# Two layers, a spectral block and a triangle product: TensorE gets unread products in seven of its waits per batch

## The chip, the cores and the metric

The kernel runs on one core of a Trainium2 chip. The time is device microseconds (us) of one execution. Three executions of the kernel before took 895.13, 895.52 and 898.33 us, the median is 895.52 us.

## The reference, cut to what matters

All tensors are float32. `x` is (2, 128, 128, 128); the two batches go through the same work one after the other.

```python
def reference(x, ...):
    x = x + _L0_conv_ref(_gn(x), ...)      # layer 0
    x = x + _L1_conv_ref(_gn(x), ...)      # layer 1

def _gn(v, G=32, eps=1e-5):                # group norm over (H, W, C/G)
    ...
    return ((g - m) / jnp.sqrt(s + eps)).reshape(v.shape)

def _L0_conv_ref(x, ...):                  # 128 tokens of 128x128 per batch
    tok_n = instance_norm(tokens, norm1_w, norm1_b)
    k, q, v = (fno_layer(tok_n, ...) for each of the three)
    scores = jnp.einsum('bati,basi->bats', qh, kh) / np.sqrt(kh.shape[-1])
    attn = jnp.einsum('bats,basi->bati', jax.nn.softmax(scores, axis=-1), vh)
    attn = fno_layer(attn, p_wr, p_wi, p_bias, p_sw, p_sb, (H, W))
    attn = instance_norm(attn + tokens, attn_norm_w, attn_norm_b)
    h0 = instance_norm(attn, norm2_w, norm2_b)
    h1 = fno_layer(h0, mix_wr[0], ..., norm=True, act=True)
    h2 = fno_layer(h1, mix_wr[1], ..., norm=True)
    return instance_norm(h2, mon_w, mon_b) + attn

def fno_layer(x, wr, wi, bias, sw, sb, out_hw, norm=False, act=False):
    skip = jnp.einsum('bihw,oi->bohw', x, sw) + sb
    xf = spectral_conv(x, wr, wi, bias, out_hw)   # rfft2, mix low modes, irfft2
    if norm: xf = instance_norm(xf)
    y = xf + skip
    return jax.nn.gelu(y, approximate=False) if act else y

def _L1_conv_ref(x, ...):
    a = jax.nn.sigmoid((x @ Wa1 + ba1) * (x @ Wa2 + ba2))
    b = jax.nn.sigmoid((x @ Wb1 + bb1) * (x @ Wb2 + bb2))
    g = jax.nn.sigmoid(x @ Wg + bg)
    z = jnp.einsum('bikc,bkjc->bijc', a, b)
    return g * (_ln(z, ln2_g, ln2_b) @ Wz + bz)
```

## The kernel before, in words

Each engine has its own program, written out by hand, and the engines meet only at semaphores. TensorE's and SyncE's programs are unrolled over the two batches; ScalarE, VectorE and GpSimd run a hardware loop over them. An image of one batch is 128 partitions by 16,384 columns and is worked on in 32 tiles of 512 columns (`TILES`), four tiles to a group (`GROUPS` is 8). Of the eight PSUM banks four (`bank_a`) are handed on by the semaphores `act_full` and `act_done`, four (`bank_v`) by `vec_full` and `vec_done`. Every use of a bank is a unit with a number: `AU` numbers those of the `bank_a` chain, `VU` those of the `bank_v` chain, and the bank is the unit's number modulo 4. `free(b, n)` is the value at which the user of the same bank four units back has been read out; `emptied(b, n)` is the value at which unit n itself has been. Who empties a bank is fixed tile by tile and may be ScalarE or VectorE in either chain.

The order of the work in a batch, with the lines that matter here:

1. The tokens are transformed along one axis (matmuls L532) with sums of squares beside (L521), scaled and transformed along the other (L576, L580), transposed, and the attention is computed on low modes only (L600 to L721). ScalarE's first work of a batch are the squares of the tokens (L1029) and the read-outs of the first transforms (L1036). ScalarE reaches them after its last wait of the batch before, which is for VectorE's last product.
2. The projected attention plus the tokens, "y": for each group, 16 small products `low_modes` (L477) and four full ones (L509). VectorE scales a tile out of PSUM (L1579, L1583), ScalarE squares it with a sum (L1113).
3. The norm of y. VectorE and ScalarE turn the sums into a scale: a chain of operations of one column each and two square roots. VectorE writes `diag` (L1616), and TensorE, which waits for it, spreads the scale to rows (L750, then L754).
4. The first mixing layer, `mix(0)`: VectorE forms products of modes (L1639, L1649), TensorE adds them up through a permutation or the identity (L765), with the variance (L775) and the inverse transform (L438, L454) behind it. Then the GELU pass with its forward transform (L493, L790, L812, L826, L845, L856), `mix(1)` with the same lines, and the second layer's tiles, "p2" (L477, L493).
5. The second norm: VectorE's statistics (L1599) of the p2 tiles run behind ScalarE's read-outs, then a square root, then for each tile VectorE adds the residual (L1709), TensorE transposes it (L883, unit "x2t"), ScalarE copies it out of PSUM, for every other tile with a squared copy for the sum (L1171 to L1177), and VectorE takes statistics of the others (L1713).
6. The group norm of layer 1: from the statistics (L1719) TensorE averages over a group (L890), VectorE and ScalarE form the scale, and TensorE computes the bias (L894, L895) as soon as L1727 is done.
7. The products for a and b, unit "abx": per four tiles, four matmuls for the first factor (L904) and four for the second (L915); ScalarE adds the bias to the first (L1188), VectorE multiplies (L1746), ScalarE takes the sigmoid (L1192), TensorE transposes (L924). L911 between the first two computes the bias of the gates.
8. z (L933, L941), its norm, and the gates `gates()` (L951, L956), of which 12 tiles (`LEAD`) run ahead.
9. The last stage, `for k in range(GROUPS)`: eight matmuls for four tiles of the output (L981, unit "zz", in `bank_a`), and for k below 5 four more tiles of gates (in `bank_v`). ScalarE takes the gates' sigmoid (L1237), VectorE multiplies (L1779), and the residual is added by GpSimd for two tiles of three (L1256) and by VectorE for the third (L1784). Group k of L981 waits until VectorE has emptied group k-1. SyncE stores the output in eight pieces as the additions finish. With k 5, 6 and 7 no gates stand beside L981.

`mm` is the plain matmul. A float32 matmul of the program shows as two MATMUL and two LDWEIGHTS instructions in the profile.

Of the kernel before, what the change touches and what calls it, by code (L numbers as in the profile page):

```python
# [41 lines left out]
TILES = HW // TILE  # L42
# [68 lines left out]


LEAD = 12


def features(za, u):
# [4 lines left out]
class Units:  # L121
# [9 lines left out]
    def __call__(self, name, k=0):  # L131
# [3 lines left out]
AU = Units([("st1", 32), ("st2", 8), ("xft", 4), ("xct", 2), ("rh", 4), ("wh", 4), ("pta", 1), ("whb", 2), ("ptb", 1), ("whc", 2), ("inv0", 8), ("y", 16),  # L135
            ("inv1", 8), ("p1", 32), ("zh", 4), ("inv2", 8), ("p2", 16),
            ("x2t", 32), ("abx", 8), ("af", 4), ("lead", 8), ("znt", 4), ("zz", 32)])
VU = Units([("s2", 1), ("s2w", 1), ("s1t", 1), ("group", 2), ("s2t", 1), ("rows_gn", 1), ("xft", 4), ("sbc", 1), ("gram", 1), ("rh", 4), ("sc", 2), ("wh", 8), ("u", 2), ("bsum", 1), ("fy", 4), ("inv0", 16), ("mean", 1), ("y", 16),
            ("rows", 2), ("turned", 4), ("o0", 2), ("var0", 1), ("inv1", 16), ("zh", 4), ("hc", 2), ("hm", 4), ("o1", 2), ("var1", 1),
            ("inv2", 16), ("p2", 16), ("gn2", 1), ("bias", 2), ("ab", 16), ("z", 4), ("lead", 4), ("gate", TILES - LEAD)])  # L140

# [30 lines left out]
def group_unit(name, n, j):  # L172

    return (VU if n % 2 else AU)(name, 4 * (n // 2) + j)
# [64 lines left out]
def build(nc, x, const, places, cols, vec, proj, kernels_dram, out):  # L239
    ctx = ExitStack()  # L240
    with ctx:
# [10 lines left out]
        def K(name):  # L252
            return cst[:, CONST[name]]
# [7 lines left out]
        ident, ones = K("ident"), K("ones")  # L261
        inv1, f2h = K("inv1"), K("f2h")
# [51 lines left out]
        def A(n):  # L314
            return banks_a[n % 4]

        def V(n):
            return banks_v[n % 4]
# [8 lines left out]
        act_full, act_done = sig("act_full", AU.n), sig("act_done", AU.n)  # L327
        vec_full, vec_done = sig("vec_full", VU.n), sig("vec_done", VU.n)
# [84 lines left out]
        def _(pe):  # L413
            mm, tr = nc.tensor.matmul, nc.tensor.transpose

            pe.wait_ge(cst_in.sem, 16)
            for b in range(BATCH):
                def inverse(k, coef):

                    def claim(u, y):  # L420

                        if u < 2:
                            pe.wait_ge(vec_done.sem, vec_done.free(b, turn_unit(k, u) + 2))
                        elif y:
                            pe.wait_ge(vec_done.sem, vec_done.free(b, turn_unit(k, u)))
                        else:
                            pe.wait_ge(act_done.sem, act_done.emptied(b, AU(f"inv{k}", u - 2)))

                    for u in range(4):
                        claim(u, 0)  # L430
                        if u > 1:
                            claim(u, 1)
                        for i in range(2):
                            c = 2 * u + i
                            for y, bank in enumerate(turn_banks(k, u)):
                                rows, at = slice(64 * y, 64 * y + 64), 256 * (c > 0)
                                table = K("inv1z") if k > 0 and c == 0 else inv1[:, at:at + 256]
                                last = mm(bank[:, 256 * i:256 * i + 256], coef[rows, N * c:N * c + N],  # L438
                                          table[rows, :], start=True, stop=True)
                                if i and y:  # L440
                                    last.then_inc(vec_full.sem, 3 if u % 2 else 1)
                                elif i:
                                    last.then_inc(act_full.sem, 1)
                    pe.wait_ge(act_done.sem, act_done.emptied(b, AU(f"inv{k}", 3)))
                    pe.wait_ge(vec_done.sem, vec_done.emptied(b, turn_unit(k, 3)))
                    if k == 0:
                        pe.wait_ge(dc_set.sem, dc_set.at(b, 1))
                    for q in range(8):
                        u = 4 + q // 2
                        bank = turn_banks(k, u)[q % 2]  # L450
                        if u > 4:
                            claim(u, q % 2)
                        for j in range(4):
                            last = tr(bank[:, N * j:N * j + N], row_modes(za, 4 * q + j), ident)  # L454
                        if q % 2:
                            last.then_inc(vec_full.sem, 3 if u % 2 else 1)
                        else:
                            last.then_inc(act_full.sem, 1)
# [284 lines left out]
                        mm(V(m)[:, 0:1], fy[0:1, 0:N], ones[0:1, 0:1], start=True, stop=True).then_inc(vec_full.sem, 1)  # L743


                for k, at in enumerate((slice(0, N), slice(N, 2 * N))):
                    n = VU("rows", k)
                    pe.wait_ge(rows_ready.sem, rows_ready.at(b, k + 1))
                    pe.wait_ge(vec_done.sem, vec_done.free(b, n))
                    mm(V(n)[:, at], ones, diag[:, at], start=True, stop=True).then_inc(vec_full.sem, 1)  # L750
# [123 lines left out]
                        layer_tiles(2, A, group_unit("p2", n, 0), act_done, act_full, W("skip")[:, 2 * N:3 * N], big2, n, True)  # L874


                for g in range(TILES):
                    n = AU("x2t", g)
                    pe.wait_ge(x2_ready.sem, x2_ready.at(b, g + 1))
                    pe.wait_ge(act_done.sem, act_done.free(b, n))  # L880
                    for j in range(4):
                        at = TILE * g + N * j
                        last = tr(A(n)[:, N * j:N * j + N], big2[:, at:at + N], ident)  # L883
                    last.then_inc(act_full.sem, 1)


                n = VU("gn2")
                pe.wait_ge(gn2_ready.sem, gn2_ready.at(b, 1))
                pe.wait_ge(vec_done.sem, vec_done.free(b, n))
                mm(V(n)[:, 0:2], K("quad"), sm[:, 40:42], start=True, stop=True).then_inc(vec_full.sem, 1)  # L890
                n = VU("bias")
                pe.wait_ge(w2_ready.sem, w2_ready.at(b, 1))
                pe.wait_ge(vec_done.sem, vec_done.free(b, n))
# [80 lines left out]


                for k in range(GROUPS):
                    pe.wait_ge(act_done.sem, act_done.free(b, AU("zz", 4 * k + 3)))
                    for e in range(2):
                        for g in range(4 * k, 4 * k + 4):
                            quarter = 32 * (g % 4)  # L980
                            last = mm(A(AU("zz", g))[:, 256 * e:256 * e + 256], znt[quarter:quarter + 32, 2 * k + e, :],  # L981
                                      wzs[quarter:quarter + 32, :], start=True, stop=True)
                            if e:
                                last.then_inc(act_full.sem, 1)
                    if k < (TILES - LEAD) // 4:
                        gates(V, VU("gate", 4 * k), vec_done, vec_full, LEAD // 4 + k)

# [939 lines left out]
```

## Time and profile before

| | |
|---|---|
| median of three executions | 895.52 us |
| the profiled execution's own time | 891.33 us |
| its span | 889.6 us |
| mean granted TensorE clock | 0.934 of full speed |
| TensorE matmul busy | 759.6 us (85%) |
| VectorE busy | 535.9 us (60%) |
| ScalarE busy | 451.2 us (51%) |
| GpSimd busy | 77.4 us (9%) |

The profile is of one execution. The span runs from the first to the last record; the execution's own time is 1.7 us longer, for what lies around it. Busy time of TensorE is counted from modelled ends of pipelined matmuls. The granted clock is 1.00 for 2.4 GHz and 0.50 for 1.2 GHz; a value between is a mean over a stretch in which it changed.

### The profile page before, as it was taken

The page shows a single profiled execution, that of the slowest core. Times are in us where ns is not written, and L with a number is a line of the kernel's source. Part 1 is how long each engine was busy: PE and PEld are TensorE (multiplying, and loading weights), DVE is VectorE, ACT ScalarE, POOL GpSimd, SP SyncE. Part 2 cuts the span into 40 slices and gives each one's busy share as a digit, 9 for nine tenths or more (in the row PEclk, how much of TensorE's full clock was granted, in tenths as well). Part 3 has the DMA queues.
Part 4 walks back from the last instruction along what each step waited for, and adds up shares of the span by engine and source line. Part 5 has one row for each costly group of instructions (what it writes and reads, how often), then busy time and mean ns, then how long its engine had stood idle before and what let it go on. Part 6 is the DMA issues. An engine that isn't in the chain of part 4 may idle for free.

```text
span 889.6 us, 18558 instructions
## 1 busy us (share of the span) xinstructions
PE 759.6 (85%) x7220; PEld 527.6 (59%) x7220; DVE 535.9 (60%) x1004; ACT 451.2 (51%) x890; POOL 77.4 (9%) x64
## 2 busy tenths in 40 slices
PE   6999999798979955999699999997798886768992
PEld 5858774355655543387577678653566553535782
DVE  4653546666746798574700634558477559956765
ACT  5853426335622776454277342552556138954640
POOL 0000000001100000005710000000011000000166
PEclk9999999799997988999899999997999899979996
DMA  9892000006940000014478800000099100000044
GB/s 253 247 427 101 1 1 1 1 1 119 180 84 1 15 1 1 0 49 143 201 236 309 357 1 2 1 2 0 9 175 176 23 1 2 1 1 1 1 178 201
DMA packets 41579, 77.99 MB, mean 88 GB/s; under 512 B 1424, under 2 KB 34448, under 8 KB 35088
## 3 DMA queue, kind: packets, MB, share of 16 engines
q1 hardware_dynamic: 39184, 59.99, 18.6%
q0 software_dynamic: 2304, 16.78, 10.4%
q8 instruction: 58, 0.95, 0.4%
q14 instruction: 33, 0.27, 0.1%
HBM read 56.58 MB, written 20.19 MB: 86 GB/s over the span
## 4 chain that ended last, share of the span: by engine, by line
PE 58%; issue 24%; DVE 10%; POOL 3%; ACT 3%; DMA 1%; SPq 0%; POOLq 0%; DVEq 0%; ACTq 0%
PE bank_a L532 6%; PE bank_v L765 4%; PE bank_v L790 3%; PE bank_v L509 3%; PE bank_v L683 3%; PE bank_a L477 3%; POOL big L1256 3%; PE bank_v L438 3%; PE bank_v L956 3%; PE bank_a L509 2%; PE bank_a L493 2%; PE bank_v L454 2%; DVE big L1709 2%; DVE bn L1599 2%; PE bank_v L521 2%
## 5 line engine op out<-in xcount | busy, mean ns | idle before, releaser
L1256 POOL TENSOR_TENSOR big<-big 128x512 f32<-128x512 f32 x44 | 63.1, 1461 | 336.7 <-DVE big L1779 336.7
L883 PE MATMUL bank_a<-cst,big 128*128 128x128 f32 x256 | 42.4, 299 | 27.9 <-DVE big L1709 27.5
L1779 DVE TENSOR_TENSOR big<-bank_a,big 128x512 f32<-128x512 f32 x64 | 40.9, 684 | 37.4 <-PE bank_a L981 37.4
L1138 ACT ACTIVATE big<-bank_a,gs 128x512 f32<-128x512 f32 x64 | 38.8, 689 | 34.1 <-PE bank_a L493 34.1
L1672 DVE COPY h1w<-bank_v 128x512 f32<-128x512 f32 x64 | 41.3, 687 | 23.3 <-PE bank_v L790 23.3
L1249 POOL DMA_DIRECT2D big<-x x16 | 14.0, 876 | 470.8 <-DVE big L1678 470.8
L883 PEld LDWEIGHTS bank_a<-cst,big 128*128 128x128 f32 x256 | 29.7, 150 | 41.9 <-DVE big L1709 41.7
L1113 ACT ACTIVATE za<-big 128x512 f32<-128x512 f32 x64 | 40.3, 630 | 27.0 <-DVE big L1583 13.0
L956 PEld LDWEIGHTS bank_v<-wgs,big 128*128 128x128 f32 x384 | 43.8, 192 | 9.1 <-issue 9.1
L956 PE MATMUL bank_v<-wgs,big 128*128 128x128 f32 x384 | 46.1, 278 | 0.0
L1036 ACT ACTIVATE big<-bank_a 128x260 f32<-128x260 f32 x64 | 37.3, 636 | 14.6 <-PE bank_a L532 14.6
L1709 DVE SCALAR_TENSOR_TENSOR big<-big,sm 128x512 f32<-128x512 f32 x64 | 44.5, 742 | 0.3
L532 PE MATMUL bank_a<-cst,za 128*128 128x128 f32 x256 | 36.3, 304 | 6.8 <-DMA za<-x 6.0
L1599 DVE BATCH_NORM_STATS2 bn<-big 128x6 f32<-128x512 f32 x64 | 38.8, 678 | 5.2 <-ACT big L1162 5.1
L1125 ACT ACTIVATE zb<-bank_v 128x512 f32<-128x512 f32 x8 | 4.3, 594 | 73.9 <-PE bank_v L765 73.9
L532 PEld LDWEIGHTS bank_a<-cst,za 128*128 128x128 f32 x256 | 34.4, 217 | 12.5 <-issue 11.7
L1237 ACT ACTIVATE big<-bank_v 128x512 f32<-128x512 f32 x40 | 23.9, 597 | 34.9 <-PE bank_v L956 34.9
L790 PE MATMUL bank_v<-cst,big 128*128 128x128 f32 x256 | 37.1, 280 | 1.8 <-ACT big L1138 0.9
L532 PEld LDWEIGHTS bank_a<-cst,zb 128*128 128x128 f32 x256 | 29.9, 192 | 9.6 <-issue 7.3
L477 PE MATMUL bank_a<-cst,zb 32*128 32x128 f32 x768 | 28.2, 283 | 8.2 <-ACT big L1138 5.2
L532 PE MATMUL bank_a<-cst,zb 128*128 128x128 f32 x256 | 32.1, 278 | 3.3 <-ACT big L1036 2.1
L790 PEld LDWEIGHTS bank_v<-cst,big 128*128 128x128 f32 x256 | 27.1, 141 | 12.6 <-issue 7.1
(395 smaller groups left out, 1710.0 us busy)
## 6 DMA issues: line engine op xcount, KB each, us to landing
big<-x SPq DMA_DIRECT2D x16, 1024.0 KB, 19.1
big<-x POOLq DMA_DIRECT2D x16, 1024.0 KB, 8.1
out<-big SPq DMA_DIRECT2D x16, 1024.0 KB, 3.9
za<-x SPq DMA_DIRECT2D x16, 512.0 KB, 5.1
zb<-x SPq DMA_DIRECT2D x16, 512.0 KB, 5.0
head_tables<-big SPq DMA_DIRECT2D x1, 3328.0 KB, 30.3
big<-head_tables SPq DMA_DIRECT2D x1, 3328.0 KB, 12.8
col<-cols SPq DMA_DIRECT2D x1, 933.0 KB, 7.5
```

Of the source, the lines that this page charges most:

```text
L477: last = mm(banks(units + j)[:, N * s:N * s + N], zb[quarter, at:at + N], table[quarter, :], start=s == 0 and not ahead, stop=s == 3 and a ...
L509: mm(banks(units + j)[:, :], weights, image[:, TILE * g:TILE * g + TILE], start=False, stop=True, skip_group_check=True).then_inc(full.sem, 1)
L532: last = mm(A(n)[:, N * j:N * j + N], xh[q % 4][:, 4 * r + j, :], cst[:, 0:N], start=True, stop=True)
L790: last = tr(banks_v[g % 2][:, N * j:N * j + N], big2[:, at:at + N], ident)
L883: last = tr(A(n)[:, N * j:N * j + N], big2[:, at:at + N], ident)
L956: last = mm(banks(units + g % 4)[:, N * j:N * j + N], big1[:, at:at + N], wgs[:, :], start=False, stop=True, skip_group_check=True)
L1113: nc.scalar.activation(za[:, 1024 + TILE * (g % 4):1536 + TILE * (g % 4)], big1[:, TILE * g:TILE * g + TILE], ACT.Square, accum_out=bn[:, ...
L1256: tt(dst, dst, tile_rows(big1, g), ALU.add).then_inc(out_pool.sem, 1)
L1599: ins = v.bn_stats(bn[:, 6 * g:6 * g + 6], src[:, TILE * g:TILE * g + TILE])
L1672: v.tensor_copy(h1w[:, TILE * (k % 4):TILE * (k % 4) + TILE], banks_v[k % 2][:, :])\
L1709: stt(big2[:, at], big2[:, at], a2, big1[:, at], ALU.mult, ALU.add).then_inc(x2_ready.sem, 1)
L1779: tt(tile_rows(big1, k), A(n)[:, :].rearrange("p (e n) -> p e n", e=2), tile_rows(big1, k), ALU.mult)\
```

## The change

At seven places in each batch TensorE gets products into a PSUM bank that nobody reads: `keep_busy(bank, n)` issues n matmuls of the identity (128 by 128) with the table `inv1` (128 by 512). The next real use of the bank begins with a matmul that overwrites it.

- After the last y tile, ahead of the wait for L750: 5 products into a bank whose last y tile VectorE has emptied.
- After the last p2 tile, ahead of the transposes L883: 6 products.
- After the last L883, ahead of L890: 3 products; between L890 and L894: 2 more.
- In the last stage, ahead of L981 with k = 6 and with k = 7 (k above `LAST_GATES + 1`, which is 5): 3 products each, into a `bank_v` bank, behind a wait until the last gate's tile has been read out.

Ahead of each stands a wait that the bank is free. No other engine's program changes, and no other instruction of TensorE changes.

```diff
+LAST_GATES = (TILES - LEAD) // 4 - 1
...
             for b in range(BATCH):
+                def keep_busy(bank, n):
+
+                    for _ in range(n):
+                        mm(bank[:, :], ident, inv1[:, :], start=True, stop=True, skip_group_check=True)
...
+                pe.wait_ge(act_done.sem, act_done.emptied(b, group_unit("y", 6, 3)))
+                keep_busy(A(0), 5)
                 for k, at in enumerate((slice(0, N), slice(N, 2 * N))):
                     n = VU("rows", k)
                     pe.wait_ge(rows_ready.sem, rows_ready.at(b, k + 1))
...
+                pe.wait_ge(act_done.sem, act_done.free(b, AU("x2t")))
+                keep_busy(A(AU("x2t")), 6)
                 for g in range(TILES):
                     n = AU("x2t", g)
                     pe.wait_ge(x2_ready.sem, x2_ready.at(b, g + 1))
...
+                pe.wait_ge(act_done.sem, act_done.free(b, AU("abx")))
+                keep_busy(A(AU("abx")), 3)
                 n = VU("gn2")
                 pe.wait_ge(gn2_ready.sem, gn2_ready.at(b, 1))
                 pe.wait_ge(vec_done.sem, vec_done.free(b, n))
                 mm(V(n)[:, 0:2], K("quad"), sm[:, 40:42], start=True, stop=True).then_inc(vec_full.sem, 1)
+                keep_busy(A(AU("abx")), 2)
                 n = VU("bias")
                 pe.wait_ge(w2_ready.sem, w2_ready.at(b, 1))
...
                 for k in range(GROUPS):
+                    if k > LAST_GATES + 1:
+                        pe.wait_ge(vec_done.sem, vec_done.emptied(b, VU("gate", TILES - LEAD - 1)))
+                        keep_busy(V(VU("gate")), 3)
                     pe.wait_ge(act_done.sem, act_done.free(b, AU("zz", 4 * k + 3)))
```

## Rows read from the trace of the kernel before

**Rows 1.** The page: the granted clock in 40 slices, and the chain by line.
```profile
PEclk9999999799997988999899999997999899979996
PE bank_a L532 6%; PE bank_v L765 4%; PE bank_v L790 3%; PE bank_v L509 3%; PE bank_v L683 3%; PE bank_a L477 3%; POOL big L1256 3%; PE bank_v L438 3%; PE bank_v L956 3%; PE bank_a L509 2%; PE bank_a L493 2%; PE bank_v L454 2%; DVE big L1709 2%; DVE bn L1599 2%; PE bank_v L521 2%
```
**Rows 2.** Waits of TensorE: line, released by, us in total, times, longest.
```profile
PE bank_a L883 <- DVE big L1709: 27.5, 28, 6.3
PE bank_a L981 <- DVE big L1779: 12.8, 4, 3.2
PE bank_v L750 <- DVE diag L1616: 11.4, 2, 5.7
PE bank_v L890 <- DVE sm L1719: 5.4, 2, 2.7
PE bank_v L894 <- DVE sm L1727: 3.5, 2, 1.7
```
**Rows 3.** Stretches: length, busy of PE, PEld, DVE, ACT, POOL; clock; DMA.
```profile
164.70:170.40 5.70, 0.04 (x1) 0.00 (x0) 3.00 (x16) 3.32 (x7) 0.00 (x0) 0.84 0.00 0
170.40:178.70 8.30, 7.42 (x17) 4.56 (x18) 8.04 (x13) 0.00 (x0) 0.00 (x0) 0.50 0.00 0
322.20:347.40 25.20, 17.59 (x111) 11.48 (x111) 25.20 (x41) 24.74 (x72) 0.00 (x0) 1.00 0.00 1
354.00:359.70 5.70, 5.70 (x27) 1.52 (x31) 1.26 (x4) 0.69 (x1) 0.00 (x0) 0.50 0.01 3
379.20:383.60 4.40, 4.40 (x25) 4.40 (x26) 0.00 (x0) 2.28 (x4) 0.00 (x0) 0.61 0.00 0
...
791.20:796.60 5.40, 5.40 (x27) 1.49 (x30) 1.23 (x4) 0.69 (x1) 0.00 (x0) 0.50 0.01 3
```
**Rows 4.** Groups of instructions, TensorE, shapes apart: busy us, mean ns, idle before.
```profile
L750 PE MATMUL bank_v<-diag,cst 128*128 128x128 f32 x8 | 3.1, 501 | 11.4 <-DVE diag L1616 11.4
L607 PE MATMUL bank_v<-diag,cst 128*128 128x128 f32 x4 | 0.8, 275 | 0.0
```
**Rows 5.** Timeline, first norm and mix(0), batch 1: start us, us, instruction.
```profile
161.04 3.70 PE L509 MATMUL bank_v<-big,bt 128*128 128x512 f32 x8
...
183.50 3.60 PE L765 MATMUL bank_v<-za,cst 128*128 128x512 f32 x8
183.53 1.23 DVE L1649 TENSOR_TENSOR za<-za,zb 128x1024 f32<-128x1024 f32 x1
```
**Rows 6.** Timeline, group norm of layer 1 and the products behind it, batch 1.
```profile
353.10 0.59 PE L894 MATMUL bank_v<-sm,wabs 128*128 128x1 f32 x2 [1.74 <-DVE sm L1727]
354.05 1.93 PE L904 MATMUL bank_a<-big,wabs 128*32 128x512 f32 x8
360.73 1.03 PE L904 MATMUL bank_a<-big,wabs 128*32 128x512 f32 x8
360.83 1.28 ACT L1192 ACT_TABLE_LOAD   x1
362.12 0.63 ACT L1192 ACTIVATE zb<-zb 128x512 f32<-128x512 f32 x1
```
**Rows 7.** Timeline, end of batch 1 and start of batch 2.
```profile
436.81 1.15 PE L981 MATMUL bank_a<-wzs,zb 32*128 32x256 f32 x16 [3.16 <-DVE big L1779]
441.18 2.09 PE L981 MATMUL bank_a<-wzs,zb 32*128 32x256 f32 x16 [3.23 <-DVE big L1779]
443.29 1.89 DVE L1779 TENSOR_TENSOR big<-bank_a,big 128x512 f32<-128x512 f32 x3 [1.06 <-PE bank_a L981]
444.13 5.86 PE L532 MATMUL bank_a<-cst,za 128*128 128x128 f32 x32 [0.85 <-DVE big L1779]
452.11 2.02 PE L532 MATMUL bank_a<-cst,zb 128*128 128x128 f32 x16 [2.12 <-ACT big L1036]
```
**Rows 8.** Timeline, end of batch 2, GpSimd.
```profile
875.85 4.54 POOL L1256 TENSOR_TENSOR big<-big 128x512 f32<-128x512 f32 x3 [0.91 <-DVE big L1779]
881.10 4.16 POOL L1256 TENSOR_TENSOR big<-big 128x512 f32<-128x512 f32 x3 [0.71 <-DVE big L1779]
```

## The prediction, made before the kernel was run

> **What bounds the kernel now.** I read the page of the profile first, its clock line and the chain by line [rows 1]. The clock line shows 6, 7 or 8 tenths in nine of the forty slices, and in the chain no line has more than 6%: the end is set by a relay in which TensorE does most, so a stretch in which TensorE runs at 1.2 GHz counts only where TensorE is the one who is waited for. Then the waits of TensorE [rows 2]. They show what the change fills: 5.7 us before L750, 6.3 us before the first L883, 2.7 us before L890, 1.7 us before L894, 3.2 us before each of two L981 per batch. None of these waits gets shorter by having products in it; they end when VectorE is done. What can be won is only the clock behind them. So the third view is by stretches [rows 3]: in the first wait (164.7 to 170.4) the clock falls, and TensorE then works at 0.50 until 178.7; behind the group norm of layer 1 it works at 0.50 from 354.0 to 359.7, and in batch 2 from 791.2 to 796.6, without a gap in either.
>
> **What the products cost.** The nearest row for a 128x512 product with a 128x128 weight at full clock is L509: 8 instructions in 3.70 us [rows 5], 0.46 us each, 0.92 us per product of the program. Against the waits: 5 products 4.6 of 5.7 us; 6 products 5.5 of 6.3; 3 products 2.8 of 2.7 before L890; 2 products 1.8 of 1.7 before L894; 3 products 2.8 of 3.2 before each L981. Five of the seven end early. The two in the group norm end about when the wait does. The last ones' drain is in the 3.70, so 0.46 is a little high: between 0 and 0.2 us late each, and I take 0.1 us for each, 0.4 us over both batches. The added waits for a free bank are met: each bank's last tile was read out well before TensorE's last real product ended, or, for the gates, ScalarE needs only its last sigmoid and nothing in TensorE's queue behind it was due before VectorE's product. Of the other engines none has an instruction more.
>
> **First norm and mix(0).** L750 is waited for by VectorE directly. At the low clock its instructions show 501 ns, and the same shape in L607 shows 275 ns [rows 4]: about 0.25 us sooner, twice. In mix(0) VectorE's products pace L765. In batch 1 the last of them is ready at 183.53 + 1.23 = 184.76, and TensorE ends at 183.50 + 3.60 = 187.10 [rows 5], 2.34 us later, where four instructions at full clock need 4 x 0.46 = 1.85; so the backlog from the cold start costs 0.45 us. In batch 2 the clock came back sooner, and the same lag leaves 0.1 us. But L750 and L754 are few and narrow and TensorE has another gap before L765, so the clock may still fall once between 170 and 178. Bounds: 0 to 0.7 us a batch; I take 0.5, together 1.0 us.
>
> **Second norm.** The six products buy nothing. From 322.2 to 347.4 VectorE is busy 25.20 of 25.20 us, at a clock of 1.00, and TensorE 17.59 [rows 3]: the stage is paced by L1709 and L1713. The first transposes come about half a microsecond sooner, and ScalarE has caught up long before the end in either case. 0, bounds 0 and 0.4 us a batch. If the cover went (TensorE late by more than ScalarE can make up), it would cost the overrun; at 5.5 of 6.3 it doesn't.
>
> **Group norm and the products for a and b: the large term.** From L894 to the first sigmoid ScalarE needs 353.10 to 362.12, 9.0 us [rows 6]. Rebuilt at full clock: L894 and L895 end at 353.65 instead of 354.05; the first L904 takes 1.03 instead of 1.93, until 354.7; L911 0.4, until 355.1; L915 1.03, until 356.1; the second L904 adds its 0.86 to 357.0; ScalarE's bias read-out 0.69, then the table load 1.28 [rows 6] puts the sigmoid at 359.0. That is 3.1 us sooner. From the other side: the cold stretch is full of work for 5.7 us, half of which is 2.85, and 0.3 for the narrow products before it. Batch 2 has 5.4 us, so 2.7 + 0.3 = 3.0. Behind it the stage runs in step, so the start carries through. Together 6.1 us. What is late next is ScalarE with its table load, already in the sum. Bounds: 3.5 us for both (if another execution's clock comes back 1.3 us earlier in each batch anyway, and half of the rest is eaten by ScalarE) and 6.5.
>
> A place where the Trainium skill speaks against this. The trace first: through 25.2 us in which TensorE does nothing but the transposes L883, with 17.59 us busy, the clock is 1.00 [rows 3]. The Trainium skill, page "TensorE: Matmul & The Clock Gate", Part 4 on the PE-mode transpose, says that full clock does not engage for the transpose mode, as it isn't counted as TensorE being busy in the same way. By that rule the three products before L890 would meet a low clock and overrun; that is the slow rival below. The trace does not agree for these float32 transposes, so it gets little chance.
>
> **Last stage.** With k = 7, L981 takes 2.09 us at the low clock and 1.15 with k = 6 at the full one, and VectorE waits for it 1.06 us [rows 7]. Warm, VectorE starts 0.9 us sooner. In batch 2 GpSimd is busy until 875.85 + 4.54 = 880.39 and starts its last three at 881.10 [rows 8], so only 0.7 us reaches the end. In batch 1 the 0.9 us passes through VectorE's last product to ScalarE, whose first read-out of batch 2 releases L532 at 452.11 [rows 7].
>
> But there something is given back. The 32 instructions of L532 at 444.13 take 5.86 us cold, until 450.0, and the wait behind them is 2.1 us [rows 7]. Warm they take twice 2.02, start at 443.2 and end at 447.3, and the next L532 is released at 451.2. TensorE idles 3.9 us instead of 2.1, longer than the 3.2 us waits behind which the clock is lost now, and nobody fills this one. Behind it TensorE is the bound (L532 leads the chain [rows 1]). The shortest cold stretch in the rows is that from 379.2: (1.00 - 0.61) / 0.50 x 4.40 = 3.4 us, worth 1.7 us. So the boundary between the batches gives 0.9 - 1.7 = -0.8 us; bounds +0.9 (the clock holds) and -2.5 (a cold stretch of twice the length, less the gain). I take -0.8, and with 0.7 at the end the last stages are worth -0.1 us.
>
> **The sum.** 1.0 + 0 + 6.1 - 0.1 - 0.4 = 6.6 us. When the work shifts by microseconds, other dips fall differently; the one before z (clock 0.61 in the stretch from 379.2, 3.4 us cold and full of work [rows 3], worth 1.7 us) may go or stay in each batch, and so may those of mix(1). I give them +0.4 us net. That makes 7.0 us: 891.3 - 7.0 = 884.3 us for an execution like the profiled one. The profiled one is 4.2 us faster than the median of 895.52; I take the difference for dips that fall otherwise from one execution to the next, which the change doesn't cure beyond its own places, and put the same 7.0 us on the median: 888.5 us.
>
> **The rivals.**
> A, given back. The gains come at the named places, but the clock is lost in new places, as the sum has it only once: at the batch boundary with a stretch of twice the length (-1.7 more) and in front of z or in mix(1) one dip longer (-1.7). For it: six waits of one to two microseconds remain unfilled, and every shift moves them against the clock's falls. Against: the dips before z are at their worst already. 7.0 - 3.4 = 3.6 us: 892.
> B, it doesn't do what it says: the unread products don't hold the clock, or the two before L894 leave it to fall, and L904 starts at 0.50. For it: the weight is an identity, nearly all zeros. Against: the transposes L883 multiply by the same identity and the clock held [rows 3]. The 6.1 goes, 0.9 us of the rest stays: 894.6.
> C, more: both dips before z go (3.4 us) and the batch boundary keeps its clock (+1.7): 883.
> D, slower. The products meet a low clock when they start. By L904's ratio, 1.93 to 1.03 [rows 6], each program product takes 1.73 us. Then they overrun by 2.9, 4.1, 2.5, 1.7 and twice 2.0 us in each batch, 15 us, 30 in all: 925. It decides from the point where the clock ahead of a place is 0.50; a mere 0.1 us late each doesn't. For it only the rule on transposes; against it the clock of 1.00 from 322.2 to 347.4 [rows 3], and full-clock durations just ahead of the other places: L509 at 0.46 us an instruction [rows 5], L981 with k = 6 at 1.15 us [rows 7].
>
> **How the numbers follow.** The forecast case, 885 to 891, has 0.60; A 0.17; B 0.10; C 0.10; D 0.03. No change means within 0.5%, 4.5 us, about what a measurement of this kernel can tell; so faster is below 891.0. Faster: 0.57 of the forecast case, 0.02 of A, all of C: 0.69. Slower: D and a little of B: 0.04. The rest is 0.27. The range for 8 in 10 reaches from C's near side past A and stops short of B: 882.5 to 893.5 us.
>
> **What would show each step.** The clock at 1.00 from 348 on through L904 and L915, and the first sigmoid 6 us after L894 instead of 9: the large term. L750 at about 275 ns. L883 starting as long after L1709 as now, and the stage just as long. L890 and L894 starting within 0.2 us after L1719 and L1727. The last L981 at 1.15 us in both batches. After L532 in batch 2 a wait of about 4 us and a clock of 0.50 behind it: the give-back. The prediction is wrong if L904 still starts cold, or if it is warm and the sigmoid isn't sooner, or if several cold stretches turn up where there were none.

## The result, and the profile after

The changed kernel takes 884.79 us (median of 20 executions, 880.39 to 893.74); the kernel before, also run 20 times, takes 891.58 us (886.42 to 898.33). The ratio is 0.9945, with a 95% interval of 0.9922 to 0.9968: some 4.9 us less (0.55% of 891.58), between 2.9 and 7.0. The two medians divided by each other would give 0.9924, 6.8 us less. The ratios leave out executions more than 1.5% above the fastest of their own kernel: one of the change's 20 (893.74) and, of the runs below, two of e4's 12. Forecast were 888.5 us and 7.0 us less. The profiled executions are 7.65 us apart, 891.33 and 883.68 us, where the forecast for the second of them was 884.3.

The products stand in six waits of each batch, not seven: 5, 6, 3, 2, 3 and 3 of them, 22 in all.

The page after: the granted clock in 40 slices, and the start of the chain by line (the answer to [rows 1]).

```profile
PEclk9999999989998999999999999999999899999998
...
PE bank_a L539 6%; PE bank_v L774 4%; PE bank_v L799 3%; PE bank_v L516 3%; PE bank_v L690 3%; PE bank_a L484 3%; POOL big L1273 3%; PE bank_v L445 3%; PE bank_v L970 3%; PE bank_a L516 2%; PE bank_a L500 2%; PE bank_v L461 2%; DVE bn L1616 2%; PE bank_v L528 2%; DVE big L1726 2%
```

Nine slices stood below 9 tenths before, now four do, and the mean clock went from 0.934 to 0.969. The chain is made of the same lines. `keep_busy` is L423; TensorE's other lines have moved down by 7 to 17 (L750 is L759, L883 is L894, L890 is L903, L894 is L908, L904 is L918, L981 is L998, L532 is L539), those of VectorE, ScalarE and GpSimd by 17.

Waits of TensorE after: line, released by, us in total, times, longest (the answer to [rows 2]).

```profile
PE bank_a L894 <- DVE big L1726: 17.4, 28, 0.9
...
PE bank_a L539 <- ACT big L1053: 4.4, 1, 4.4
PE bank_v L759 <- DVE diag L1633: 2.8, 2, 1.4
PE bank_a L998 <- DVE big L1796: 1.7, 4, 0.5
```

The waits are full: 6.3 us ahead of the first transpose became 0.9, 5.7 ahead of L759 became 1.4, 3.2 ahead of L998 became 0.5, and those of the group norm (2.7 and 1.7 before) are gone. One wait is new, 4.4 us ahead of L539.

Stretches after, columns as in [rows 3]: the first norm, behind it, the second norm, the group norm, behind it, and then the start of batch 2 and the stretch behind the new wait.

```profile
167.00:172.80 5.80, 4.44 (x11) 1.69 (x9) 3.02 (x17) 3.32 (x7) 0.00 (x0) 1.00 0.00 0
172.80:181.40 8.60, 6.63 (x18) 3.78 (x19) 8.34 (x14) 0.00 (x0) 0.00 (x0) 0.60 0.00 0
315.40:321.70 6.30, 5.38 (x14) 2.14 (x12) 5.70 (x13) 2.86 (x6) 0.00 (x0) 1.00 0.00 0
350.40:355.90 5.50, 5.37 (x18) 2.36 (x16) 4.15 (x16) 1.13 (x4) 0.00 (x0) 1.00 0.00 0
355.90:361.40 5.50, 5.50 (x52) 1.70 (x51) 2.01 (x5) 2.68 (x4) 0.00 (x0) 1.00 0.00 0
446.30:450.60 4.30, 0.00 (x0) 0.00 (x0) 0.00 (x0) 2.90 (x4) 0.44 (x1) 1.00 0.61 250
450.60:454.10 3.50, 3.42 (x20) 3.23 (x24) 0.00 (x0) 3.50 (x6) 0.00 (x0) 0.56 0.42 126
```

In every filled wait shown here the clock is 1.00. Behind the group norm it now stays there (0.50 before, [rows 3]); behind the first norm it falls all the same (0.60); behind the new wait it falls to 0.50 (the mean of that stretch is 0.56).

Timeline after, group norm of layer 1, batch 1 (the answer to [rows 6]).

```profile
350.44 2.74 PE L423 MATMUL bank_a<-cst 128*128 128x512 f32 x6
...
353.09 0.16 DVE L1736 SCALAR_TENSOR_TENSOR sm<-sm 128x2 f32<-128x2 f32 x1
353.31 0.38 PE L903 MATMUL bank_v<-sm,cst 128*128 128x2 f32 x2
353.55 1.96 PE L423 MATMUL bank_a<-cst 128*128 128x512 f32 x4
355.22 0.15 DVE L1744 TENSOR_SCALAR sm<-sm 128x1 f32<-128x1 f32 x1
355.43 0.38 PE L908 MATMUL bank_v<-sm,wabs 128*128 128x1 f32 x2
355.97 1.07 PE L918 MATMUL bank_a<-big,wabs 128*32 128x512 f32 x8
360.08 1.28 ACT L1209 ACT_TABLE_LOAD   x1
361.38 0.63 ACT L1209 ACTIVATE zb<-zb 128x512 f32<-128x512 f32 x1
```

The products are over when L903 and L908 can go: each starts some 0.06 us after VectorE's L1736 and L1744 end. L918 takes 1.07 us instead of 1.93, and the sigmoid comes 5.95 us after L908 started (361.38 - 355.43), where it was 9.02 (362.12 - 353.10, [rows 6]).

Timeline after, the end of batch 1 and the start of batch 2 (the answer to [rows 7]).

```profile
437.13 2.84 PE L423 MATMUL bank_v<-cst 128*128 128x512 f32 x6
...
440.43 1.15 PE L998 MATMUL bank_a<-wzs,zb 32*128 32x256 f32 x16 [0.45 <-DVE big L1796]
...
442.43 3.81 PE L539 MATMUL bank_a<-cst,za 128*128 128x128 f32 x32 [0.86 <-DVE big L1796]
...
450.68 3.44 PE L539 MATMUL bank_a<-cst,zb 128*128 128x128 f32 x16 [4.44 <-ACT big L1053]
454.04 1.24 PE L528 MATMUL bank_v<-h1w,cst 128*32 128x512 f32 x8
455.21 2.05 PE L539 MATMUL bank_a<-cst,zb 128*128 128x128 f32 x16
```

The last L998 is fast (1.15 us, 2.09 before), the 32 instructions of L539 take 3.81 us instead of 5.86, TensorE then waits 4.44 us instead of 2.12, and the next 16 take 3.44 us where they took 2.02.

To see where the time went I took, in both traces, the start of the same instruction at the end of each stage, and the difference of the two from one stage to the next (after less before; a minus is a gain):

| step | batch 1 | batch 2 |
|---|---|---|
| start of batch 1 to the attention (not a place of the change: +0.7 because an input landed later, +1.5 from a clock dip at 14.1) | +2.26 | |
| first transforms of batch 2, behind the new wait | | +1.65 |
| first norm, and mix(0)'s products | 0.00, +0.10 | 0.00, 0.00 |
| second norm | 0.00 | 0.00 |
| group norm to the first sigmoid | -3.29 | -3.16 |
| last stage to VectorE's last product | -0.75 | -0.76 |
| places that nobody touched (attention, centre transform, mix(1)) | 0 | -0.93, -1.66, -1.27 |

Together -7.8, and some +0.2 of small ones make the 7.6 between the two spans. The places of the change and the start of batch 2 hold 6.2 of it; the rest is what fell otherwise elsewhere, clock dips and the 0.7 us of the input.

### The profile page after: what moved, and what is told of

Same layout as the page of the kernel before. It is cut to its first block, busy times and chain, and to the rows that moved or that the text cites. A ratio compares the mean times of both kernels' runs of the same rounds, so it can differ in the third digit from the quotient of the medians.

```text
span 882.0 us, 18734 instructions
## 1 busy us (share of the span) xinstructions
PE 785.5 (89%) x7308; PEld 532.7 (60%) x7308; DVE 535.9 (61%) x1004; ACT 452.1 (51%) x890; POOL 77.2 (9%) x64
## 4 chain that ended last, share of the span: by engine, by line
PE 59%; issue 23%; DVE 10%; POOL 3%; ACT 3%; DMA 1%; SPq 0%; POOLq 0%; DVEq 0%; ACTq 0%
PE bank_a L539 6%; PE bank_v L774 4%; PE bank_v L799 3%; PE bank_v L516 3%; PE bank_v L690 3%; PE bank_a L484 3%; POOL big L1273 3%; PE bank_v L445 3%; PE bank_v L970 3%; PE bank_a L516 2%; PE bank_a L500 2%; PE bank_v L461 2%; DVE bn L1616 2%; PE bank_v L528 2%; DVE big L1726 2%
## 5 line engine op out<-in xcount | busy, mean ns | idle before, releaser
L894 PE MATMUL bank_a<-cst,big 128*128 128x128 f32 x256 | 42.0, 287 | 17.6 <-DVE big L1726 17.4
L894 PEld LDWEIGHTS bank_a<-cst,big 128*128 128x128 f32 x256 | 26.8, 141 | 34.0 <-DVE big L1726 34.0
L539 PE MATMUL bank_a<-cst,zb 128*128 128x128 f32 x256 | 35.0, 295 | 6.7 <-ACT big L1053 4.4
L539 PEld LDWEIGHTS bank_a<-cst,zb 128*128 128x128 f32 x256 | 32.7, 207 | 13.1 <-issue 10.6
L539 PE MATMUL bank_a<-cst,za 128*128 128x128 f32 x256 | 33.9, 290 | 6.8 <-DMA za<-x 6.0
L539 PEld LDWEIGHTS bank_a<-cst,za 128*128 128x128 f32 x256 | 31.9, 204 | 12.2 <-issue 12.2
```

The source lines that it names most:

```text
L539: last = mm(A(n)[:, N * j:N * j + N], xh[q % 4][:, 4 * r + j, :], cst[:, 0:N], start=True, stop=True)
```

## The experiments

All are edits of the changed kernel; every ratio is to the kernel before on the same chip, with its 95% interval. In none of them is a part of the computation left out, the extra products are unread. The clock dips behind some of TensorE's waits, not behind the same ones in every trace, and a run has one trace for its 6 to 12 executions. So a single trace is read by the step that the edit touches, and the traces of the other runs show whether that step comes out so without the edit too. Where a step is given for a run, it is against the trace of the kernel before, unless the text says otherwise.

**Only the group norm's products** (e1_gn_only).

```diff
-                keep_busy(A(0), 5)
...
-                keep_busy(A(AU("x2t")), 6)
...
-                        keep_busy(V(VU("gate")), 3)
```

(with the waits ahead of them)

> Only the five products of layer 1's group norm (3 before L890, 2 before L894); those of the norms of y and p2 and of the last stage are left out. Theory G (the gain is the clock behind the group norm): from L894 to the first sigmoid 5.9 us instead of 9.0 in each batch, so 6.2 us faster than before, ratio 0.993, as fast as the whole change or up to 1 us slower. Rival R (the gain is spread over the places, the last stage gives 1.5 and the first norm 1): 3.5 us faster at most, ratio 0.996.

Measured: 885.59 us, ratio 0.9944 (0.9916 to 0.9972), the same as the whole change. Stretches of this kernel, the group norm and what follows it:

```profile
347.00:352.00 5.00, 4.27 (x17) 2.11 (x16) 4.16 (x12) 2.21 (x6) 0.00 (x0) 1.00 0.00 0
352.00:360.00 8.00, 7.92 (x58) 2.55 (x56) 3.45 (x12) 3.54 (x6) 0.00 (x0) 1.00 0.01 2
```

The clock holds, the step to the sigmoid is 3.30 and 3.16 us shorter, the first transforms of batch 2 lose nothing (0.00) and the last stage gains nothing (-0.02 in batch 1, and 0.5 longer than before in batch 2). So the five program products in two waits of each batch carry the whole measured gain, within the width of the intervals.

**All but those** (e2_without_gn).

```diff
-                keep_busy(A(AU("abx")), 3)
...
-                keep_busy(A(AU("abx")), 2)
```

> The whole change without the five products of the group norm. Theory G: the stretch from L894 to the first sigmoid stays at 9.0 us in both batches; the norms' products move nothing; the last stage gives 0.75 us at the end of each batch and a cold stretch at the start of batch 2 takes 1.6 back: within 1 us of before, ratio 0.999 to 1.001. Rival R: 2.5 us faster, ratio 0.997.

Measured: 890.82 us, ratio 0.9998 (0.9969 to 1.0026). The same stretch and its first products and table load, in this kernel:

```profile
348.40:355.00 6.60, 6.30 (x30) 2.35 (x34) 1.88 (x8) 0.69 (x1) 0.00 (x0) 0.52 0.00 0
```

```profile
349.64 1.93 PE L915 MATMUL bank_a<-big,wabs 128*32 128x512 f32 x8
...
356.17 1.28 ACT L1206 ACT_TABLE_LOAD   x1
```

The 1.93 us are those of [rows 6]: cold again, and that step gains only 0.47 and 0.45 us. The last stage gains 0.76 in each batch and batch 2's start gives back 1.74. Over its 12 executions the mean clock is 0.961, above e1's 0.943, and the kernel is 5 us slower than e1: the clock that the other products bring back is spent in the waits themselves or on work that others pace, or is lost again at the start of batch 2.

**Without the first two norms' products** (e3_gn_and_last).

```diff
-                keep_busy(A(0), 5)
...
-                keep_busy(A(AU("x2t")), 6)
```

> The change without the products behind y (5) and behind p2 (6). If they are worth nothing, as the two traces say (L1616 to the mixed modes 16.2 us in all four cases): the time of the whole change, ratio 0.993 to 0.995. If the 1.0 us of the first norm and mix(0) exists on the average, as forecast: 1.0 us slower than the whole change.

Measured: 888.0 us, ratio 0.9952 (0.9924 to 0.9981). The give-back is there (+2.24), and in this trace further dips fell in mix(0) (+0.80) and the inverse behind it (+2.96). The medians of e1, e3 and the change lie within 3.2 us and their intervals overlap; what the norms' products are worth can't be told from nothing here.

**The group norm's products doubled** (e5_gn_double), the question being what an overrun costs.

```diff
-                keep_busy(A(AU("abx")), 3)
+                keep_busy(A(AU("abx")), 6)
...
-                keep_busy(A(AU("abx")), 2)
+                keep_busy(A(AU("abx")), 4)
```

(and only these, as in e1)

> Only the group norm's products, and twice as many: 6 before L890 and 4 before L894. Theory: the length of the products has to fit the wait; 5.4 us against a wait of 2.7 and 3.6 against 1.9 end 2.7 and 1.8 us late, 9.0 us in two batches, while the clock's 6.2 us stay. Sum 3 us slower than before, ratio 1.003, and in the trace the stretch from L1716 of before to the first sigmoid 1.3 us longer than before (11.4) in each batch. Rival (late products are absorbed by ScalarE's table load and the read-outs): as fast as with 3 and 2, ratio 0.994.

Measured: 895.44 us, ratio 1.0053 (1.002 to 1.0087). Timeline of this kernel, the same place as above:

```profile
348.12 5.32 PE L423 MATMUL bank_a<-cst 128*128 128x512 f32 x12
353.27 0.28 PE L899 MATMUL bank_v<-sm,cst 128*128 128x2 f32 x2
353.41 3.68 PE L423 MATMUL bank_a<-cst 128*128 128x512 f32 x8
356.93 0.28 PE L904 MATMUL bank_v<-sm,wabs 128*128 128x1 f32 x2
357.36 1.06 PE L914 MATMUL bank_a<-big,wabs 128*32 128x512 f32 x8
```

L899 and L904 now start behind the products and not behind VectorE. From VectorE's statistics to the table load it is 11.79 us in both batches, where it was 8.08 in e1 and 11.37 before: 3.7 us a batch for 5 program products more. Those five last 4.3 us by the rows (5.32 - 2.74 and 3.68 - 1.96); the rest was still free in the waits. Expected were 1.3 us a batch more than before, and it is 0.42: the ratio came out near the expected 1.003 without the step doing so. The 7.4 us of both batches stand against 9.9 between the medians of e5 and e1 (which ran on different chips) and 5.0 between their profiled executions; what makes up the difference is not shown. With a warm clock (L914 takes 1.06 us), then, the overrun alone eats the gain: this is the line between filling a wait and stretching it.

**The new wait filled** (e4_gap_filled).

```diff
+                        if b > 0 and q == 2 and r == 0:
+                            keep_busy(V(VU("s2")), 4)
                         pe.wait_ge(act_done.sem, act_done.free(b, n))
```

> The whole change, and four more products at the start of batch 2, between the first 32 instructions of the first transform and the next 16, where TensorE waits 4.4 us for ScalarE. Theory: the cold stretch behind this wait (451.0 to 454.4 in the trace of the changed kernel) goes, the next 16 instructions take 2.0 us instead of 3.4, and it is 1.6 us faster than the change, ratio to before 0.9925. Rival (ScalarE sets the pace there, or the products of 3.7 us end late): no faster than the change.

Measured: 886.26 us, ratio 0.993 (0.9892 to 0.9967), not to be told from the change by time. Timeline of this kernel, start of batch 2:

```profile
443.14 3.60 PE L423 MATMUL bank_v<-cst 128*128 128x512 f32 x8
447.66 2.05 PE L541 MATMUL bank_a<-cst,zb 128*128 128x128 f32 x16 [0.92 <-ACT big L1055]
...
458.12 2.05 PE L541 MATMUL bank_a<-cst,zb 128*128 128x128 f32 x16 [0.67 <-DMA zb<-x]
```

The L541 behind the wait takes 2.05 us (3.44 in the change): the clock held. The step still gives back 0.95 instead of 1.65 us, because a few transforms further on the next wait is for the input from DRAM (0.67 us, the last line). In its profiled execution other dips cost 1.57 us in the attention and 4.23 in batch 2's mix(0); a gain of 0.7 is too small to be seen beside such dips.

**The new wait and the two waits ahead of z** (e6_gap_and_z): e4, and

```diff
+                        if k == 9:
+                            pe.wait_ge(act_done.sem, act_done.free(b, AU("af")))
+                            keep_busy(A(AU("af")), 1)
                         pe.wait_ge(ab_ready.sem, ab_ready.at(b, k - 1))
...
+                keep_busy(A(AU("af")), 1)
                 pe.wait_ge(vec_done.sem, vec_done.emptied(b, abt_unit(7)))
```

> The whole change, four products in the wait at the start of batch 2, and in each batch one product before the last transpose L924 and one before L933, where TensorE waits 1.0 and 1.4 us and the clock falls ahead of z in every trace so far (6 traces, 12 batches). Theory: the cold 3.4 us over L933 and L941 go, from the first L1195 to L1757 4.6 us becomes about 3, so 3 us faster than the change in two batches besides the boundary's 0.7: ratio to before 0.990. Rival: L933 and L941 are not what z waits for, or one product of 0.9 us is too little to hold the clock: ratio 0.994.

Measured: 881.29 us, ratio 0.989 (0.9842 to 0.9939). A stretch of this kernel, ahead of z in batch 1, and one in batch 2's last stage:

```profile
373.60:379.70 6.10, 5.47 (x36) 3.82 (x35) 3.35 (x4) 2.63 (x5) 0.00 (x0) 1.00 0.00 1
...
834.40:841.20 6.80, 6.80 (x34) 6.12 (x29) 3.39 (x5) 1.79 (x3) 4.17 (x3) 0.50 0.23 95
```

The dip ahead of z is gone in both batches, 1.64 and 1.65 us for two program products each, what the forecast had priced it at (1.7). It is gone in all eight batches of the four traces with these products (e6, e8, e9, e10). Of the 18 batches in the nine other traces 15 have it; the three without it are both of e7 and one of e5, so it can also go by a shift alone. The last stage of batch 2 lost 2.47 us to a dip that was not there before: cold for 6.8 us, TensorE busy for all of them. Batch 1 lost 5.6 us to dips in mix(0), the inverse behind it and the first GELU tiles, where nothing was edited.

**mix(0) and mix(1) filled** (e7_mix_filled): the change, and five single products in each batch, one ahead of the first L765 and one ahead of L775 in each mixing layer, and one ahead of L866.

```diff
+                        if k == 0:
+                            keep_busy(A(0), 1)
                         pe.wait_ge(mixed.sem, mixed.at(b, 6 * layer + k + 1))
...
+                    keep_busy(A(0), 1)
                     for k in range(CH):
...
+                keep_busy(A(0), 1)
                 n = VU("hm", 3)
```

> The whole change, and single products in three more waits: before the first L765 of each mixing layer (waits of 1.6 and 1.2 us), before L775 (0.8 us), and before L866 (0.8 us). Theory from the traces: the step over L438 and L454 of mix(1) varies by up to 2.9 us between traces, with the clock at 0.50 there or not, and that over mix(0) by 0.4; held warm, mix(1) ends 1 to 2 us sooner on the average and mix(0) 0.3: 2 to 4 us faster than the change in two batches, ratio 0.991. Rival: each product is late by 0.1 to 0.2 us and the narrow L775 lets the clock fall all the same: no faster, ratio 0.994 to 0.995.

Measured: 882.63 us, ratio 0.990 (0.9862 to 0.9938), and the eight executions lie between 881.3 and 883.6, where the change's twenty spread over 13 us. mix(1) and its inverse take 2.95 and 1.33 us less; all four traces with these products (e7 to e10) show 2.8 to 3.0 and 1.3, and of the others some show a gain there and some don't. mix(0), however, was not saved. Timeline of this kernel behind the first norm, and the first product of z:

```profile
173.17 2.07 PE L423 MATMUL bank_a<-cst 128*128 128x512 f32 x2 [1.08 <-DVE gs L1686]
175.03 6.39 PE L776 MATMUL bank_v<-zb,cst 128*128 128x512 f32 x12
...
374.00 1.97 PE L951 MATMUL bank_a<-cst,za 128*128 128x128 f32 x16 [1.36 <-DVE za L1773]
```

The added product itself meets the low clock (1.04 us an instruction, against 0.46 warm) and ends after VectorE's first product was ready. It also doesn't stand in the wait: in `mix` the wait for the free bank comes first, `keep_busy` behind it, and the row shows the wait, for L1686's read-out, ahead of the added product (1.08 us; 1.84 in e8 and e9). A product ahead of that wait was not tried. By the first GELU tiles 1.9 and 2.2 us are lost against before; e8, e9 and e10 lose 1.6 to 2.6 us there in each batch, the change and e11 at most 0.1. In seven of the eight batches of e7 to e10 some 1.3 to 1.5 of it are a dip at the first GELU tiles, behind a wait of 2.6 us for ScalarE. A product put behind the wait, where the clock has already fallen, is an overrun.

z is warm here in both batches (L951 takes 1.97 us, 2.85 in the change), though its waits are unfilled (1.36 us in the last line). In its place the clock falls behind the first gates, which costs 1.6 us in each batch.

**Both together** (e8_all_filled): e6 and e7.

> The two before together. If the fillings add up: 5 to 7 us faster than the change, ratio to before 0.987. If they shift the same loss from place to place: as the better of the two, 0.991.

Measured: 881.33 us (880.09 to 883.26), ratio 0.989 (0.9847 to 0.9933), no better than either alone. The dips moved again: what z gained (1.62 and 1.63 us) was lost behind a wait of 1.34 us ahead of the first gates (1.6 in each batch, which leaves the last stage 0.83 and 0.88 longer where it had gained 0.76), and the start of batch 2's attention lost 2.09.

**Both without the norms' products** (e10_no_norm_products): e8 less the five and the six.

```diff
-                keep_busy(A(0), 5)
...
-                keep_busy(A(AU("x2t")), 6)
```

> The kernel with all waits filled, less the five products behind y and the six behind p2. If these two are worthless (the waits behind them are paced by VectorE): as fast as with them, ratio to before 0.989 to 0.990, 3 to 4 us faster than the change. If mix(0) needs a warm start now that a product stands ahead of its L765: 1 us slower than with them, 0.991.

Measured: 881.44 us, ratio 0.9907 (0.9875 to 0.9939). The same as e8 within the intervals: the eleven program products per batch ahead of the first two norms can go.

**The two places that e8 lost** (e9_rest_filled): e8, and

```diff
+                if b > 0:
+                    pe.wait_ge(act_done.sem, act_done.free(b, AU("st2")))
+                    keep_busy(A(AU("st2")), 1)
...
+                pe.wait_ge(vec_done.sem, vec_done.free(b, VU("gate")))
+                keep_busy(V(VU("gate")), 1)
                 pe.wait_ge(act_done.sem, act_done.emptied(b, AU("znt", 3)))
```

> All waits filled, and two more products: one ahead of L547 in batch 2 (the clock fell behind it in the last trace and cost 2.1 us over L576) and one ahead of the first L981 of each batch (a wait of 1.3 us; the clock fell behind it in three traces of the filled kernels, for up to 2.5 us). If both hold the clock: 1 to 3 us faster than with all waits filled, ratio to before 0.986. Rival: what is narrow or short stays below what holds the clock, and each product adds 0.1 us: 0.989, no difference.

Measured: 878.42 us (876.59 to 881.80), ratio 0.9866 (0.9829 to 0.9903): the fastest of all by median, 1.34% below the kernel before. Its interval overlaps those of e8 and e10, so what the last two products add is not shown by the time. Its clock line, and its z stage and first gates:

```profile
PEclk9999999999999999999999999998999999999998
```

```profile
374.54 1.02 PE L423 MATMUL bank_a<-cst 128*128 128x512 f32 x2
376.09 1.97 PE L960 MATMUL bank_a<-cst,za 128*128 128x128 f32 x16 [0.53 <-DVE za L1784]
...
397.73 1.02 PE L423 MATMUL bank_v<-cst 128*128 128x512 f32 x2
399.24 1.15 PE L1013 MATMUL bank_a<-wzs,zb 32*128 32x256 f32 x16 [0.48 <-ACT zb L1264]
```

Two slices of forty are left below 9 tenths. One product ahead of the first gates is enough for L1013 at 1.15 us, and the last stage gains its 0.76 us again in both batches: the 1.6 us at the gates are won back. The other product, in batch 2, does less: behind it the clock still falls, for 3.4 us (6.8 in e8), and the attention still loses 0.7 us.

**The change once more** (e11_change_again), on the chip of e9 and e10.

> The changed kernel as it is, once more, beside the two others on the same chip: 5 to 6 us faster than before, ratio 0.9945, executions spread over 10 us or more as in the first series (880.4 to 893.7).

Measured: 884.49 us (881.47 to 891.01), ratio 0.9945 (0.9913 to 0.9976). The ratio of the result comes again. Its interval and that of e9, beside which it ran, don't overlap.

## Why the prediction came out as it did

The time lay in the range and the change was faster, as forecast. The steps, one by one:

- **Group norm and the products for a and b, 3.1 and 3.0 us: right.** 3.29 and 3.16 measured, shown by the timeline after and by e1 and e2, which have it and lack it. The surplus of 0.2 is that VectorE's L1744 itself came 0.21 sooner, since L903 takes 0.38 us at full clock.
- **First norm and mix(0), 1.0 us together: wrong.** It gave 0.00 and, with mix(0)'s products, +0.10 and 0.00. The step that failed reads "L750 is waited for by VectorE directly". Timeline before, VectorE behind L750, and after, the same place:

```profile
171.07 0.28 DVE L1621 TENSOR_SCALAR m1s<-col,sm 128x128 f32<-128x128 f32 x1
...
171.28 1.22 DVE L1625 TENSOR_TENSOR za<-big,bank_v 128x1024 f32<-128x1024 f32 x1
```

```profile
172.84 0.49 PE L759 MATMUL bank_v<-diag,cst 128*128 128x128 f32 x2 [1.41 <-DVE diag L1633]
...
173.48 0.28 DVE L1638 TENSOR_SCALAR m1s<-col,sm 128x128 f32<-128x128 f32 x1
173.67 1.21 DVE L1642 TENSOR_TENSOR za<-big,bank_v 128x1024 f32<-128x1024 f32 x1
...
176.73 5.56 PE L774 MATMUL bank_v<-zb,cst 128*128 128x512 f32 x7 [1.64 <-DVE gs L1682]
```

  VectorE starts its product 0.21 and 0.19 us after the start of its own m1s operation, without idle time in either trace: L750's result was there. A faster L750 shortens nothing. And the second half of the term, the backlog in mix(0), came back because the clock fell after the filled wait. Two stretches after, in which it falls:

```profile
172.80:174.60 1.80, 1.47 (x11) 1.28 (x11) 1.70 (x6) 0.00 (x0) 0.00 (x0) 0.99 0.00 0
174.60:181.40 6.80, 5.16 (x9) 2.50 (x9) 6.64 (x9) 0.00 (x0) 0.00 (x0) 0.50 0.00 0
```

  It is at 0.50 from 1.8 us behind the end of the wait until 181.4, 8.6 us behind the start of L759; before, it came back 8.3 us behind the start of L750 (178.7). And the seven instructions of L774 from 176.73 take 5.56 us, 0.79 each. e7 shows that a product put just ahead of them comes too late. The forecast had named this fall as possible and still priced it at 0.5 a batch; it was the lower bound, 0. L759 takes 326 ns an instruction, where 275 were forecast.
- **Second norm, 0: right.** 0.00 in both batches; the stage is VectorE's, as [rows 3] had it.
- **Last stage, 0.9 and 0.7 us: right but for 0.15 us in batch 1.** 0.75 and 0.76.
- **The give-back at the start of batch 2, 1.7 us: right.** 1.65; the wait was to grow to 3.9 us and grew to 4.44. That the fall of the clock is its cause is shown by e1, which has no longer wait and no loss, by the rows of the change, and by e4, in which the clock holds and 0.7 us of it comes back. In the change TensorE resumes 1.43 us sooner than before (450.68 against 452.11), L539 then takes 1.42 us longer and L528 0.17 (1.24 against 1.07), and the next L539 starts 0.16 us later than before:

```profile
455.05 2.05 PE L532 MATMUL bank_a<-cst,zb 128*128 128x128 f32 x16
```

  That is the whole 1.65 without a wait for the input. But filling this wait can't win all of it: in e4 the next thing waited for is the input's DMA, for which the forecast had no term, and 0.95 us stays lost.
- **Overruns, 0.4 us: too large.** None can be seen; L903 and L908 start on VectorE's heels. The price of 0.92 us per program product was a little high: in e5 each further one takes 0.86 (4.3 us for five).
- **Other dips, 0.4 us gained: a mere allowance**, and 1.4 in the profiled pair, the input's 0.7 us of loss counted in. That it has the right sign is luck. The executions suggest that this term decides the scatter: those of the change with a mean clock of 0.969 to 0.971 take 880.4 to 883.7 us, those with 0.956 to 0.960 take 890.2 to 893.7.

By the medians beside each other 6.8 us was gained, by the paired ratio 4.9, and 7.0 is the upper edge of its interval. The term that failed is 1.0 of the 2.1 us between; the overruns that were not there work the other way (0.4). That the median stood 3.7 us below the forecast, while the gain was if anything smaller, comes from the starting point: over 20 executions the kernel before takes 891.58 us, not the 895.52 of the three that the forecast was put on.

The forecast speaks of seven waits, five of which end early; there are six, and four. Its costs are those of the six, so the sum is not touched.

The rivals: B and D are excluded, since the clock is 1.00 through the filled waits and L918 starts warm. A had the clock lost in new places: there was one more, at 14.1 in batch 1 (+1.5), and others went. C had both dips before z go; both stayed. The rule of the Trainium skill weighed in the forecast (page "TensorE: Matmul & The Clock Gate", Part 4 on the PE-mode transpose, that full clock does not engage for it) is not borne out: the three products behind the transposes end in 2.74 us, 0.46 an instruction, which is the full clock, as the 1.00 in [rows 3] had it.

## What to carry to other kernels

Fill a wait with unread products only where TensorE is the bound right behind it: read the stretch behind the wait, and if TensorE isn't busy throughout at the low clock, the products buy nothing (the 11 of the change's 22 program products a batch that stand ahead of the two norms did not). Count them so that they end before the wait does, since too many cost their whole time (e5), and then look for the next wait that has grown because everything ahead of it is faster; here one program product in most of the short waits that were left, and four in the new long one, took the ratio from 0.9945 to 0.9866. Put the product ahead of every semaphore wait of the instruction that it covers: in e7 it stood between two, behind the one that lasted. And judge a filled wait with the next waits behind it: e8 won 1.6 us at z and lost 1.6 at the gates.

## What the hardware showed that I had not expected

- The mean granted clock is no measure of the time between kernels: e2 has 0.961 and 890.8 us, e1 0.943 and 885.6 us. Within one kernel it is: the executions of the change that lost more clock are the longer ones.
- How widely the executions of one kernel differ seems to depend on these waits too. The kernel before spreads over 12 us, the change over 13 (9.5 in e11), e6 over almost 9; with the mixing layers filled it is some 3 in e7 and e8, 5 in e9, 6 in e10. These are 6 to 8 executions each against 20 and 12, and only one of each has a trace, so the reason is not shown. The Trainium skill, page "TensorE: Matmul & The Clock Gate", Part 1, says that for modelling the ramp penalty is under 1% of a typical kernel span. That sentence is of one ramp; this kernel's clock fell again and again (nine of 40 slices below 9 tenths, [rows 1]), and e9 won 1.3% back (0.97% to 1.7%). That all of e9's gain is clock is argued from its trace's steps and not tested alone.
- A filled wait does not protect what comes after it: behind the first norm 5.8 us at 1.00, with TensorE busy for 4.44 of them and idle for the last 1.4, were followed within 1.8 us by 0.50, though TensorE was busy 1.47 of these 1.8 with narrow products.
- What stays open: what makes a dip fall at one short wait and not at the next of the same length in another execution. The traces show only that dips come and go at places that nobody touched, as at z in e7.
